# Pair interactions: planned rounds of partition sums per unit, and folds in place

## What was changed

- A function `plan` places every round of sums and every part of y at a unit instead of at a pair of units. It takes one at a time, at least three units after the one before, or two where two or more are ready, the one with the earliest deadline first. A folded group may be summed from 12 units after its start, an unfolded one from 7 units, and a part of y from 5 units after the end of its bank.
- The lower half of the rows of a round is issued ahead of a unit, and the upper half behind the following unit. The terms of every unit are issued upper half first; before, the order changed with the round.
- The order of the groups within the banks follows the plan. Each round waits for the end of the one before.
- The products with even and odd number in a group go to rings of their own, `firsts` (7 groups) and `seconds` (3 groups). GpSimd adds the second onto the first in place, and the ring `folds` is gone. The two rings hold as much memory as the two before.
- ScalarE's copies stand in the order of the plan. The last output leaves by the queues of SyncE and ScalarE, one half each.
- The rows of x_quads and of the kernel matrix are laid out in another order on the host, with as many bytes. The branches for `dma`, `halved` and `by_pool` are there in the code but their lists are empty.

The diff, cut to its core (blank lines are left out):

```diff
-PRODUCT_RING = 3
-FOLD_RING = 4
+FIRST_RING = 7
+SECOND_RING = 3
+DMA_RING = 4
...
-VISITS = {g + (2 if kind == "in" else 4 if g + 1 in IN_GROUP else 3): g for g, (kind, a, u) in enumerate(GROUPS)}
-VISITS = dict(sorted(VISITS.items()))
-Y_AT = {27: (0, 0), 28: (0, 1), 29: (0, 2), 34: (0, 3), 35: (1, 0), 36: (1, 1), 37: (1, 2), 38: (1, 3)}
-SUM_ORDER = list(VISITS.values())
...
+DMA_GROUPS = ()
+HALVED = ()
+POOL_UNITS = ()
+LAG = {"pool": 12, "in": 7, "dma": 14, "halved": 16, "bank": 6, "y": 5}
+HASTE = {"pool": 8, "in": 1, "dma": 6, "halved": 6, "y": 16}
+SPACING, CROWD = 3, 2
 LAST_UNFOLDED = (29, 30)
-def folded(t, g):
-    return GROUPS[g][0] == "quad" and not (t == TILES - 1 and g in LAST_UNFOLDED)
-FOLD_ORDER = [(t, g) for t in range(TILES) for g in range(G) if folded(t, g)]
-FOLD_AT = {tg: f for f, tg in enumerate(FOLD_ORDER)}
...
+def plan():
+    waiting, placed, rounds, last, free = [], {}, {}, -SPACING, 0
+    for now in range(7 * N):
+        t, at = divmod(now, N)
+        if at % GROUP == 0:
+            g = at // GROUP
+            kind = "in" if GROUPS[g][0] == "in" else "halved" if g in HALF_OF else "dma" if g in DMA_GROUPS else "pool"
+            due = now + LAG[kind]
+            if kind == "in":
+                waiting += [(due, due + HASTE[kind], t, ("sum", g, c)) for c in range(2)]
+            elif kind != "halved":
+                waiting.append((due, due + HASTE[kind], t, ("sum", g, 0)))
+            elif HALF_OF[g]:
+                waiting.append((due, due + HASTE[kind], t, ("halved", *next(pair for pair in HALVED if g in pair))))
+        ready = [w for w in waiting if w[0] <= now and (w[3][0] == "y" or now >= free)]
+        if now - last < (SPACING if len(ready) < CROWD else 2) or not ready:
+            continue
+        best = min(ready, key=lambda w: (w[1], w[2:]))
+        waiting.remove(best)
+        last, (_, _, of, item) = now, best
+        placed[of, item] = now - N * of
+        if item[0] == "y":
+            continue
+        done = rounds.setdefault(of, [])
+        done += [item[1:]] if item[0] == "halved" else [item[1:2]] if item[2] == 0 else []
+        groups = sum(map(len, done))
+        if (groups % BANK_GROUPS == 0 or groups == G) and (item[0] == "halved" or GROUPS[item[1]][0] != "in" or item[2] == 1):
+            free = now + LAG["bank"]
+            k = -(-groups // BANK_GROUPS) - 1
+            for o, b in [(0, k)] if k < BANKS - 1 else [(0, k)] + [(1, b) for b in range(BANKS)]:
+                due = now + LAG["y"] + SPACING * 2 * (o * (b + 1))
+                waiting.append((due, due + HASTE["y"], of, ("y", o, b)))
+    return dict(sorted((at, item) for (of, item), at in placed.items() if of == 4))
+SLOTS = plan()
+ROUNDS = [item[1:] if item[0] == "halved" else item[1:2] for item in SLOTS.values() if item[0] != "y"]
+SUM_ORDER = list(dict.fromkeys(g for groups in ROUNDS for g in groups))
+BANK_ENDS = [max(at for at, item in SLOTS.items() if item[0] != "y" and item[1] in SUM_ORDER[BANK_GROUPS * k:BANK_GROUPS * k + BANK_GROUPS])
+             for k in range(BANKS)]
+Y_ENDS = [max(at for at, item in SLOTS.items() if item[:2] == ("y", o)) for o in range(2)]
...
-        products = sb("products", [128, PRODUCT_RING, GROUP, 2, COLS])
-        folds = sb("folds", [128, FOLD_RING, 2, 2 * COLS])
+        firsts = sb("firsts", [128, FIRST_RING, 2, 2 * COLS])
+        seconds = sb("seconds", [128, SECOND_RING, 2, 2 * COLS])
...
+        def home(t, g, i):
+            at = G * t + g
+            return (firsts[:, at % FIRST_RING], seconds[:, at % SECOND_RING])[i % 2][:, i // 2, :]
+        def wait_home(eng, t, g, i):
+            before = G * t + g - (FIRST_RING, SECOND_RING)[i % 2]
+            if before >= 0:
+                if i % 2 and how_folded(*divmod(before, G)):
+                    wait_second_added(eng, *divmod(before, G))
+                else:
+                    eng.wait_ge(rounds_summed, summed(*divmod(before, G)))
...
-            def half_sums(t, g, c, h, second):
+            def half_sums(t, g, c, h):
                 nonlocal rounds
-                if second:
+                if h == 0:
+                    if rounds:
+                        pe.wait_ge(rounds_summed, rounds)
+                    if c == 0:
+                        wait_bank(t, g)
+                    if how_folded(t, g):
+                        wait_second_added(pe, t, g)
+                    else:
+                        wait_products(pe, t, g)
+                    sum_rows(t, g, c, slice(0, 64), 0, True).then_inc(sums_half_done, 1)
+                    rounds += 1
+                else:
                     pe.wait_ge(sums_half_done, rounds)
-                elif c == 0:
-                    sum_wait(t, g)
-                mm = sum_rows(t, g, c, slice(64 * h, 64 * h + 64), 64 * h, not second)
-                if not second:
-                    mm.then_inc(sums_half_done, 1)
+                    sum_rows(t, g, c, slice(64, 128), 64, False).then_inc(rounds_summed, 1)
...
-            def two_units(t, g, i, beside, h):
-                if beside:
-                    beside(h, False)
-                    half_terms(t, g, i, 1 - h, False)
-                    half_terms(t, g, i, h, True)
-                    half_terms(t, g, i + 1, 1 - h, False)
-                    half_terms(t, g, i + 1, h, True)
-                    beside(1 - h, True)
-                else:
-                    for j in range(i, i + 2):
-                        half_terms(t, g, j, 0, False)
-                        half_terms(t, g, j, 1, True)
...
+            def beside(t, g, i):
+                at = GROUP * g + i
+                of, item = (t, SLOTS[at]) if at in SLOTS else (t - 1, SLOTS.get(at + N))
+                if of < 0 or item is None or of == TILES - 1 and item[0] != "y" and tail(of, item[1]):
+                    return []
+                if item[0] == "y":
+                    return [partial(half_y, of, *item[1:])]
+                if item[0] == "sum":
+                    return [partial(half_sums, of, *item[1:])]
+                if halved(of, item[1]):
+                    return [partial(halved_sums, of, item[1:])]
+                return [partial(half_sums, of, g, 0) for g in item[1:]]
             rounds = parts = 0
...
+            open_halves = []
             for t in range(TILES):
                 for g in range(G):
                     wait_inputs(t, g)
-                    if (t, g) == (0, min(VISITS)):
-                        pe.wait_ge(consts_landed, 32)
-                    which = (t, VISITS[g]) if g in VISITS else (t - 1, VISITS.get(g + G))
-                    part = (t, *Y_AT[g]) if g in Y_AT else (t - 1, *Y_AT.get(g + G, ()))
-                    if which[0] < 0 or which[1] is None:
-                        two_units(t, g, 0, None, 0)
-                    else:
-                        two_units(t, g, 0, partial(half_sums, *which, 0), rounds % 2)
-                    if which[0] >= 0 and which[1] is not None and not folded(*which):
-                        two_units(t, g, 2, partial(half_sums, *which, 1), rounds % 2)
-                    elif part[0] >= 0 and len(part) == 3:
-                        two_units(t, g, 2, partial(half_y, *part), parts % 2)
-                    else:
-                        two_units(t, g, 2, None, 0)
-
+                    for i in range(GROUP):
+                        if (t, GROUP * g + i) == (0, min(SLOTS)):
+                            pe.wait_ge(consts_landed, 32)
+                        begun = beside(t, g, i)
+                        for what in begun[:1]:
+                            what(0)
+                        half_terms(t, g, i, 1, False)
+                        half_terms(t, g, i, 0, True)
+                        for what in open_halves:
+                            what(1)
+                        for what in begun[1:]:
+                            begun[0](1)
+                            what(0)
+                        open_halves = begun[-1:]
+
+            for what in open_halves:
+                what(1)
             last = TILES - 1
...
-            sum_group(last, 28)
-            pe.wait_ge(products_ready, N * TILES - 2)
+            remaining = [g for g in SUM_ORDER if tail(last, g)]
+            for g in remaining[:-2]:
+                sum_group(last, g)
+            pe.wait_ge(products_ready, units_by(False, last, G - 1, 1))
             for k in range(BANKS - 1):
-                y_part(1, k, last_y[1])
-            sum_group(last, 29)
-            sum_group(last, 30)
+                y_part(1, k)
+            for g in remaining[-2:]:
+                sum_group(last, g)
             pe.wait_ge(sums_saved, BANKS * TILES)
+            pe.wait_ge(y_parts_done, parts)
             for o in range(2):
-                y_part(o, BANKS - 1, last_y[o]).then_inc(y_ready, 1)
+                y_part(o, BANKS - 1).then_inc(last_y_ready, 1)
...
-            for f, (t, g) in enumerate(FOLD_ORDER):
```

(231 more changed lines are left out.)

70 lines of the change are left out of this document (32 added, 38 removed).

## The program it belongs to

```python
rows, cols = np.triu_indices(32, k=1)          # 496 pairs of 32 fields
p = feat_emb[:, rows, :]                       # feat_emb (2048, 32, 64) float32
q = feat_emb[:, cols, :]
pij = jnp.einsum('bpe,dpe,bpd->bp', p, kernel, q)   # kernel (64, 496, 64)
return pij @ W.T + b                           # W (256, 496), y (2048, 256)
```

## The kernel as it stood

| what | value |
|---|---|
| time, median of 3 (lowest, highest) | 608.75 us (608.69, 609.08) |
| the profiled execution: its time, its span | 609.27 us, 607.4 us |
| PE busy | 597.1 us, 98%, 10576 matmul instructions |
| DVE busy | 568.6 us, 94%, 496 instructions |
| POOL busy | 503.1 us, 83%, of them 110 folds of 4596 ns in the mean |
| ACT busy | 16.2 us, 3% |
| granted TensorE clock | 1.00 of full speed |
| DMA | 68.89 MB, mean 113 GB/s |
| idle of DVE before its products, put down to PE | 26.9 us, 59 times |
| idle of POOL before its folds, put down to DVE | 86.8 us, 51 times |

### Profiler output for the unedited kernel

How to read it: one execution, slowest core, us unless ns; L and a number is a source line. 1 busy time by engine, 2 the same in 40 slices (tenths; PEclk the granted TensorE clock), 3 DMA queues, 4 the chain that set the end, 5 groups by cost and what they waited for, 6 DMA issues and landing times.

```text
span 607.4 us, 22199 instructions
## 1 busy us (share of the span) xinstructions
PE 597.1 (98%) x10576; PEld 287.4 (47%) x10576; DVE 568.6 (94%) x496; ACT 16.2 (3%) x25; POOL 503.1 (83%) x114
## 2 busy tenths in 40 slices
PE   6999999999999999999999999999999999999997
PEld 1344444455455454445545545444445545444551
DVE  4999999999999999999999999999999899999982
ACT  0001000000000000000000000000000000000001
POOL 1979699889995979979999569996999677999680
PEclk9999999999999999999999999999999999999999
DMA  8994600163206150044310633006340245000000
GB/s 336 419 417 171 244 2 2 53 262 107 71 20 218 38 217 2 3 168 173 103 49 19 228 114 132 2 2 244 112 134 21 63 166 175 2 2 3 3 2 36
DMA packets 13482, 68.89 MB, mean 113 GB/s; under 512 B 1616, under 2 KB 1744, under 8 KB 11344
## 3 DMA queue, kind: packets, MB, share of 16 engines
q1 hardware_dynamic: 10368, 56.63, 25.8%
q10 hardware_dynamic: 3024, 10.84, 4.5%
HBM read 65.37 MB, written 2.10 MB: 111 GB/s over the span
## 4 chain that ended last, share of the span: by engine, by line
PE 98%; DMA 1%; ACT 1%; issue 0%; ACTq 0%
PE terms L247 78%; PE sums L277 16%; PE y_ps L315 4%; DMA k_sb<-in_k 1%; PE terms L344 0%; ACT L419 0%; ACT pair_sums L419 0%; PE y_ps L344 0%; ACT y_sb L423 0%; ACT products L423 0%; ACTq L425 0%; ACTq L422 0%; ACTq L418 0%
## 5 line engine op out<-in xcount | busy, mean ns | idle before, releaser
L247 PE MATMUL terms<-x_sb,k_sb 64*32 64x512 f32 x7936 | 588.0, 594 | 5.6 <-DMA k_sb<-in_k 5.4
L408 POOL TENSOR_TENSOR folds<-products 128x2048 f32<-128x2048 f32 x110 | 502.9, 4596 | 87.6 <-DVE products L398 86.8
L398 DVE TENSOR_TENSOR products<-terms,quad_x 128x1024 f32<-128x1024 f32 x448 | 514.5, 1215 | 26.2 <-PE terms L247 25.3
L247 PEld LDWEIGHTS terms<-x_sb,k_sb 64*32 64x32 f32 x7936 | 211.8, 106 | 234.0 <-issue 82.2
L277 PE MATMUL sums<-folds,sel_sb 64*32 64x512 f32 x1752 | 227.4, 589 | 0.5 <-ACT pair_sums L419 0.5
L277 PEld LDWEIGHTS sums<-folds,sel_sb 64*32 64x32 f32 x1752 | 55.9, 107 | 55.4 <-issue 29.8
L398 DVE TENSOR_TENSOR products<-terms,inner_x 128x1024 f32<-128x1024 f32 x48 | 55.5, 1217 | 1.6 <-PE terms L247 1.6
L315 PE MATMUL y_ps<-pair_sums,wt_sb 64*32 64x512 f32 x432 | 56.1, 589 | 0.0
L277 PE MATMUL sums<-products,sel_sb 64*32 64x512 f32 (+1 forms) x416 | 51.3, 589 | 0.0
L419 ACT COPY pair_sums<-sums 128x512 f32<-128x512 f32 x16 | 9.4, 586 | 451.9 <-PE sums L277 451.9
L277 PEld LDWEIGHTS sums<-products,sel_sb 64*32 64x32 f32 (+1 forms) x416 | 13.5, 107 | 12.4 <-issue 5.1
(11 more groups left out here) (1 smaller groups left out, 0.1 us busy)
## 6 DMA issues: line engine op xcount, KB each, us to landing
inner_x<-in_x_in SPq DMA_DIRECT2D x12, 2048.0 KB, 9.0
x_sb<-in_x SPq DMA_DIRECT2D x32, 512.0 KB, 9.2
quad_x<-in_x_quads SPq DMA_DIRECT2D x28, 512.0 KB, 4.0
k_sb<-in_k ACTq DMA_DIRECT2D x1, 1792.0 KB, 37.1
out_y<-y_sb ACTq DMA_DIRECT2D x7, 256.0 KB, 3.2
k_sb<-in_k ACTq DMA_DIRECT2D x1, 1536.0 KB, 30.7
k_sb<-in_k ACTq DMA_DIRECT2D x1, 1280.0 KB, 26.2
k_sb<-in_k ACTq DMA_DIRECT2D x4, 256.0 KB, 18.3
```

The source lines that it names most:

```text
L247: mm = pe.matmul(terms[n % TERM_RING][32 * q:32 * q + 32, h, :], k_sb[64 * h:64 * h + 64, at + 32 * q:at + 32 * q + 32], x_sb[64 * h:64 * ...
L398: nc.vector.tensor_tensor(products[:, (G * t + g) % PRODUCT_RING, i], terms[n % TERM_RING][:, :, :], xi, ALU.mult).then_inc(products_ready, 1)
L408: nc.gpsimd.tensor_tensor(folds[:, f % FOLD_RING], z[:, :, 0, :], z[:, :, 1, :], ALU.add).then_inc(folds_ready, 1)
```

## On the chip

The kernel now needs 1.0% more time.

The change made the kernel slower. The median went from 608.91 us to 615.35 us (614.92 to 615.63); the ratio is 1.0105, 95% interval 1.0087 to 1.0122. The profiled execution took 614.92 us with a span of 613.1 us.

What follows compares the result with a forecast made beforehand. TensorE (568 us) and VectorE (564 us) bound the kernel by turns; of some 20 us of VectorE gaps 8 stay and 12 are gained, 608.75 - 12 = 596.75, say 597 us. No range was given, only a slower case of about 622 us.

Steps and rivals of the forecast that it cites:

- what is lost is lost by bunching: TensorE (568 us) and VectorE (564 us) have equal totals; bunched rounds leave VectorE idle 25 us, about 4 at the start.
- The 2.68 us that the forecast read for two units: Timeline before: with two rounds in a group, two units take 2.68 us on VectorE instead of 2.28.
- the sum: Forecast arithmetic: 608.75 us less 12 us gained from VectorE's gaps gives 596.75, say 597 us.
- The change adds and removes almost no work: Whole kernel: the change only spreads the rounds, to one in 2.95 units, where the engines balance (3.41 against 3.44 us).
- some 20 us of gaps: VectorE's gaps that spreading the rounds attacks; 8 us were to stay and 12 us to be gained.
- the mean distance of 2.95 units: Plan of rounds: 42 a tile over 124 units are one in 2.95, where TensorE and VectorE balance.
- 8 us of the gaps were kept: Around parts of y, rounds still come every second or third unit; 40% of VectorE's gaps, 8 us, stay.
- The strongest way to a slower end: TensorE: same-half meetings or the added wait cost 0.17 us for each of 164 rounds, 28 us, ending at about 622 us.
- The first half: Of the slower case: the fixed order puts blocks of the same row half behind each other, each meeting costing 0.17 us.
- The second half: Of the slower case: the added wait between rounds costs 0.17 us for each of 164 rounds, 28 us.
- the folds stay as long as they are: GpSimd: folds stay 4.6 us for a group of 4.55 with pauses at unfolded groups, so it just keeps up.
- the 12 of the forecast: Predicted gain of 12 us from VectorE's gaps by spreading the rounds, from 608.75 to 596.75 us.

## Looking back

### Why the prediction was wrong

The forecast was 597 us; the kernel took 615.35 us. **The main cause is a wait that the change adds**: a round of sums may begin only once the round before it has ended, and nine times a tile the plan puts a round or part exactly two units behind another of its kind, so that the upper half of one is issued immediately ahead of the lower half of the next. In the timeline TensorE then starts nothing until the wait is over. Two units with a round take 2.94 to 3.44 us there instead of 2.57, 35 times in the kernel, 18.0 us together. With the plan changed in one rule only, that no two rounds of one kind are closer than three units, and everything else left, the kernel took 597.58 us, 17.8 us less. With the row halves alternating, the plan of the change took 611.46 us without the waits and 624.50 us with them: 13.0 us for the waits alone.

Point by point:

- Both engines have the same total, TensorE at 0.86 us and VectorE at 1.138 us a unit, "and what is lost is lost by bunching": this is right for the kernel before. Its 78 pairs of rounds two units apart took 2.60 us in the mean, 1.8 us over the full pace of 2.57 in all, and those four units apart took 4.54 us, which is VectorE's pace. (The 2.68 us that the forecast read for two units is one of the slower pairs.) What the sum took for granted is that evenly spaced rounds reach the full pace in any order of the halves. With rounds of a kind three units apart the kernel took 597.58 us with the fixed order and 613.51 us with the alternating one.
- "The change adds and removes almost no work", so that of some 20 us of gaps 12 are gained: this is the step that failed. Work is not the only thing that fills TensorE's time. The diff has a new wait ahead of the lower half of each round; the sum puts it at nothing, and it cost 18 us. The rule of the plan that allows two units where two rounds are ready places rounds where this wait is met at once. Nobody has to run anything to see it: the order of a close pair is upper half of one, then lower half of the next, with no terms between them. The forecast took the mean distance of 2.95 units for the distance; a wait is paid at the smallest one.
- Around the parts of y the rounds still come every second or third unit, for which 8 us of the gaps were kept: the places two apart are 13 a tile, and 9 of them are of one kind. A part of y behind a sum, or a sum behind a part, has another counter and bank and does not wait: such a pair took 2.59 us. Being two units apart is not what costs TensorE its time.
- The strongest way to a slower end was that blocks of one row half meet in the fixed order, or that the wait between rounds costs 0.17 us for each of 164 rounds, 28 us, which would give 622 us. The first half was the wrong way round. The fixed order is cheaper than the alternating one, by 9.2 us with the waits and the plan of the change, and by 15.9 us with sums three apart. The second half named the cause, with a wrong size and number: 0.36 to 0.87 us, 35 times, and nothing elsewhere.
- That the folds stay as long as they are, and the end too, was right. A fold took 4.594 us in the mean against 4.596, the end grew by 0.8 us, and with places, order and wait as before but rings and folds as changed, the kernel took 609.41 us, ratio 1.0011.

So the change holds a gain and a loss. Evenly spaced rounds in the fixed order gained 11.4 us over the kernel before (597.58 against 608.98 us), close to the 12 of the forecast. That this came out is partly luck, since the forecast saw the fixed order only as a danger, and with the alternating order the same spacing took 613.51 us, more than the kernel before. The fixed order needs the wait, and the wait is almost free where at least one unit of terms stands between two rounds (3.44 us in the mean for 3.43). The Trainium skill, "TensorEngine Tiling (Array Packing)", section "Restrictions and Gotchas", says that different row tiles can't access one PSUM bank at the same time and that software has to see to it: that is why one needs either the wait or the alternating order, and no run here tried to do without both. The Trainium skill, "TensorE: Matmul & The Clock Gate", section "Step-by-step: what each phase is for", says that the end phase of a matmul overlaps the start of the next one, and that an isolated one cannot hide it. The trace agrees: in a stream the next pass over the same row half starts 0.43 us after the one before (221.23 and 221.66 us), and the block behind the wait starts at 222.42, 0.74 us after the one it waits for (221.68).

### What to carry to other kernels

When a change spaces work out, list the smallest distances in the new schedule and not the mean, and look at what is issued directly on either side of each new wait: a wait for the engine's own previous result was free here with a unit of other work between (3.44 us for 3.43), and cost 0.36 us or more without it. And an order of issue that costs almost nothing in one schedule need not be free in another: the alternating halves cost TensorE at most 1.8 us in the close pairs of the old plan, and 15.9 us in the plan with rounds three units apart.

### What the runs showed of the hardware

With the array split into two halves of 64 rows, the order in which blocks are issued to the halves has a price at the same number of instructions. Rounds that always begin with the lower half, with terms always upper half first, ran at 3.43 us for three units and a round (3.45 in the mean of 100), which is the full pace. Rounds that begin with each half in turn took 3.52 us in the mean, 3.12 to 3.98. Over the kernel this was 15.9 us (597.58 against 613.51 us), more than the whole change was expected to bring. In that kernel a sum and a part of y next to each other ran at the full pace in all 16 places where they begin in the same half, and lost 0.43 us in the mean in the 27 places where they begin in different halves. It is not a matter of the change of halves alone: in the kernel before, the sums two units apart begin in different halves too and took 2.57 us in the mean, the full pace. Why a change of halves costs time in one place and not in the other was not isolated.
